# Second cross-attention: negated scores with their least value as the exponential's bias, and results added two groups ahead

## What was changed

In the diff the query eviction multiplies by -1/8, so the scores come out negated and scaled; the mask is added with a factor of -10 in place of 10. VectorE takes the least value of each row and head in place of the greatest, the subtraction is gone, and ScalarE's Exp computes exp(-s + least) with scale -1 and the least value as its per-partition bias. A bias holds one value for each partition, so the one Exp becomes four, one for each tile and head. AHEAD goes from 3 to 2. In VectorE's list `norm(G + 2)` moves from behind the subtraction to the end of the round; both parts of `add_result`, `statistics` and `aggregate` now stand in one round ahead of it. In ScalarE's list `deviation(G + 2)` moves from ahead of the `aoT` eviction to behind the Exps, directly ahead of `xk(G + 2)`. TensorE's and GpSimd's lists are not touched.

```diff
--- before.py
+++ after.py
@@ -716,7 +716,7 @@
 
 
     NG, NB, K = GROUPS, 4, N.top
-    AHEAD = 3
+    AHEAD = 2
     with ExitStack() as ctx:
         sb = lambda name, shape, dt=F32: ctx.enter_context(nc.sbuf_tensor("a1_" + name, shape, dt))
         ps = lambda name, shape: ctx.enter_context(nc.psum_tensor("a1_" + name, shape, F32))
@@ -731,7 +731,7 @@
         hide = sb("hide", [P, 2, 2, S])
         xn = sb("xn", [P, 2, C])
         xnT, qT = sb("xnT", [P, GT]), sb("qT", [P, 2, GT])
-        mx = sb("mx", [P, 2, H1])
+        least = sb("least", [P, 2, 2, H1])
         pr = sb("pr", [P, 2, 2, H1, S])
         prT = sb("prT", [P, 2, P])
         rec = sb("rec", [P, 2, H1])
@@ -746,8 +746,8 @@
         var_done, log_ready, rstd_ready = sem("var_done"), sem("log_ready"), sem("rstd_ready")
         hide_ready, passed = sem("hide_ready"), sem("passed")
         xn_ready, xk_done, xnT_ready, kx_ready = sem("xn_ready"), sem("xk_done"), sem("xnT_ready"), sem("kx_ready")
-        qv_done, qv_ready, s_done, h_done, mx_done = (sem(n) for n in ("qv_done", "qv_ready", "s_done", "h_done", "mx_done"))
-        d_ready, p_ready, t_done, prT_ready, o_done = (sem(n) for n in ("d_ready", "p_ready", "t_done", "prT_ready", "o_done"))
+        qv_done, qv_ready, s_done, h_done, least_done = (sem(n) for n in ("qv_done", "qv_ready", "s_done", "h_done", "least_done"))
+        p_ready, t_done, prT_ready, o_done = (sem(n) for n in ("p_ready", "t_done", "prT_ready", "o_done"))
         rec_done, ao_ready, aoT_done, aoT_ready, y_done = (sem(n) for n in ("rec_done", "ao_ready", "aoT_done", "aoT_ready", "y_done"))
         x_done, st_done = sem("x_done"), sem("st_done")
         block = ctx.enter_context(nc.Block(no_gpsimd_drain=True))
@@ -827,10 +827,9 @@
                 for k in range(K):
                     add_result(k, G, G, 0)
                 statistics(G, G % 2)
-                if G == 2:
-                    norm(0, 0)
-                    norm(1, 1)
                 aggregate(G, G % 2)
+            norm(0, 0)
+            norm(1, 1)
 
             def body(i):
                 for g in range(NB):
@@ -844,40 +843,34 @@
                         for u in range(2):
                             hb = hide[:, g % 2, u, :].rearrange("p (a k) -> p a k", a=1).broadcast_to([P, H1, S])
 
-                            last = dve.scalar_tensor_tensor(pr[:, g % 2, u, :, :], hb, 10.0, scores[:, u], ALU.mult, ALU.add)
+                            last = dve.scalar_tensor_tensor(pr[:, g % 2, u, :, :], hb, -10.0, scores[:, u], ALU.mult, ALU.add)
                         last.then_inc(h_done, 1)
                     if within(G, NG):
                         dve.wait_ge(h_done, G + 1)
-                        dve.tensor_reduce(mx[:, :, :], pr[:, g % 2, :, :, :], AX.X, ALU.max).then_inc(mx_done, 1)
-                    if within(G, NG):
-                        dve.wait_ge(mx_done, G + 1)
-                        flat = lambda t: t.rearrange("p u h k -> p (u h) k")
-                        dve.tensor_tensor(flat(pr[:, g % 2, :, :, :]), flat(pr[:, g % 2, :, :, :]),
-                                          mx[:, :, :].rearrange("p u (h a) -> p (u h) a", a=1).broadcast_to([P, 2 * H1, S]), ALU.subtract).then_inc(d_ready, 1)
-                    if within(G + 2, NG):
-                        norm(G + 2, g % 2)
+                        dve.tensor_reduce(least[:, g % 2, :, :], pr[:, g % 2, :, :, :], AX.X, ALU.min).then_inc(least_done, 1)
                     if within(G + AHEAD, NG):
-                        add_result(0, *coming)
+                        for k in range(K):
+                            add_result(k, *coming)
                     if within(G - 2, NG):
                         if needed(G - 1):
                             dve.wait_ge(y_done, G - 1)
                         t = bass.ds(2 * (G - 2), 2)
                         dve.tensor_tensor(R.x[:, t, :], ps_y[:, 0:GT].rearrange("p (u c) -> p u c", u=2), R.x[:, t, :], ALU.add).then_inc(x_done, 1)
                     if within(G + AHEAD, NG):
-                        for k in range(1, K):
-                            add_result(k, *coming)
+                        statistics(G + AHEAD, g % 2)
                     if within(G - 1, NG):
                         if needed(G):
                             dve.wait_ge(o_done, G)
                         dve.reciprocal(rec[:, :, :], out_cols[:, :, P:P + H1]).then_inc(rec_done, 1)
+                    if within(G + AHEAD, NG):
+                        aggregate(G + AHEAD, g % 2)
+                    if within(G - 1, NG):
                         if needed(G):
                             dve.wait_ge(rec_done, G)
                         for u in range(2):
                             rb = rec[:, u, :].rearrange("p (h a) -> p h a", a=1).broadcast_to([P, H1, D1])
                             last = dve.tensor_tensor(ao[:, u, :, :], out_cols[:, u, 0:P].rearrange("p (h d) -> p h d", h=H1), rb, ALU.mult)
                         last.then_inc(ao_ready, 1)
-                    if within(G + AHEAD, NG):
-                        statistics(G + AHEAD, (g + AHEAD) % 2)
                     if within(G - 2, NG):
                         if needed(G - 1):
                             dve.wait_ge(x_done, G - 1)
@@ -885,7 +878,7 @@
                         for u in range(2):
                             dve.bn_stats(R.stats[:, 2 * (G - 2) + u, :], R.x[:, 2 * (G - 2) + u, :]).then_inc(st_done, 1)
                     if within(G + AHEAD, NG):
-                        aggregate(G + AHEAD, (g + AHEAD) % 2)
+                        norm(G + AHEAD, g % 2)
             rounds(dve, body, NG // NB)
             body(NG // NB)
 
@@ -908,7 +901,7 @@
 
             def qv(G, g):
                 act.wait_ge(qv_done, G + 1)
-                act.activation(qT[:, g % 2, :], ps_qv[:, 0:GT], ACT.Copy)
+                act.activation(qT[:, g % 2, :], ps_qv[:, 0:GT], ACT.Copy, scale=-(D1 ** -0.5))
                 for h in range(H1):
                     rows = slice(h * S, (h + 1) * S)
                     last = act.activation(vx[rows, g, :, h * D1:(h + 1) * D1],
@@ -936,8 +929,6 @@
                     G, m = NB * i + g, g % 2
                     if within(G, NG):
                         masks(G, g, i)
-                    if within(G + 2, NG):
-                        deviation(G + 2, m)
                     if within(G - 2, NG):
                         if needed(G - 1):
                             act.wait_ge(aoT_done, G - 1)
@@ -949,8 +940,13 @@
                     if within(G + 1, NG):
                         qv(G + 1, (g + 1) % NB)
                     if within(G, NG):
-                        act.wait_ge(d_ready, G + 1)
-                        act.activation(pr[:, m, :, :, :], pr[:, m, :, :, :], ACT.Exp, scale=D1 ** -0.5).then_inc(p_ready, 1)
+                        act.wait_ge(least_done, G + 1)
+                        for u in range(2):
+                            for h in range(H1):
+                                last = act.activation(pr[:, m, u, h, :], pr[:, m, u, h, :], ACT.Exp, scale=-1.0, bias=least[:, m, u, h:h + 1])
+                        last.then_inc(p_ready, 1)
+                    if within(G + AHEAD, NG):
+                        deviation(G + AHEAD, m)
                     if within(G + 2, NG):
                         xk(G + 2, m)
             rounds(act, body, NG // NB)
```

## The computation

```python
# rows of x after the first experts: y = sum over the two chosen experts of weight * expert output
x = x + y
xn = _layernorm(x)                                     # mean and variance over 128 channels
q = (xn @ Wq).reshape(B, N, H, D).transpose(0, 2, 1, 3)
kv = (context @ Wkv).reshape(B, M, 2, H, D).transpose(2, 0, 3, 1, 4)
k, v = (kv[0], kv[1])
attn = jnp.einsum('bhnd,bhmd->bhnm', q, k) * SCALE     # SCALE = 64 ** -0.5
attn = jnp.where(mask[:, None, :, :], attn, -jnp.inf)
attn = jax.nn.softmax(attn, axis=-1)
out = jnp.einsum('bhnm,bhmd->bhnd', attn, v)
x = x + out.transpose(0, 2, 1, 3).reshape(B, N, C) @ Wo
```

## The kernel as it stood

| what | value |
|---|---|
| median of 3 runs | 934.32 us (934.2 to 935.04) |
| profiled execution: time | 935.1 us |
| profiled execution: span | 933.4 us |
| busy share of the span: PE / DVE / ACT / POOL | 86% / 70% / 62% / 56% |
| first and last mask-and-score addition (L847, 64 of them) | start at 526.7 and 686.8 us |

### Its profile

The page is one execution under the profiler, slowest core; times in us unless marked ns, Lnnn a source line. Parts: engine busy times, 40 slices in busy tenths (PEclk is TensorE's granted clock), DMA queues, the critical chain, the costliest instruction groups (busy, mean ns, idle before and its releaser), DMA issues. The chain is left out here.

```text
span 933.4 us, 27567 instructions
## 1 busy us (share of the span) xinstructions
PE 802.1 (86%) x9492; PEld 665.9 (71%) x9492; DVE 652.7 (70%) x2179; ACT 576.5 (62%) x1341; POOL 523.1 (56%) x645
## 2 busy tenths in 40 slices
PE   2799999999989949999992588787859999889996
PEld 1577777777777738999982355555538988779996
DVE  5678888888888826688453599998963677445554
ACT  2689898898888525666662577777757642123332
POOL 5012156655665666747655777777200566647777
PEclk9999999999999759999997799999998999989999
DMA  6010111111111823554432233323113224254531
GB/s 234 24 36 28 34 52 63 57 64 63 60 60 48 278 79 129 188 160 132 132 115 78 67 84 80 82 76 84 42 40 126 74 102 146 97 182 142 144 119 46
DMA packets 71572, 89.74 MB, mean 96 GB/s; under 512 B 23808, under 2 KB 54021, under 8 KB 70944
## 3 DMA queue, kind: packets, MB, share of 16 engines
q1 hardware_dynamic: 52864, 48.45, 17.6%
q0 software_dynamic: 17152, 39.36, 12.3%
q10 hardware_dynamic: 1440, 0.43, 0.2%
HBM read 50.47 MB, written 34.03 MB: 91 GB/s over the span
## 5 line engine op out<-in xcount | busy, mean ns | idle before, releaser
L777 POOL DMA_INDIRECT a_got<-f_rows_out,f_pos_out x128 | 123.1, 962 | 41.5 <-issue 35.3
L1184 POOL DMA_INDIRECT f_rows_in<-f_xn_all,f_pos_i x104 | 101.5, 976 | 37.7 <-issue 28.2
L1971 POOL DMA_INDIRECT out<-f1e_y,f1e_ids x72 | 76.9, 1068 | 34.8 <-DVE f1e_y L2011 20.0
L1184 POOL DMA_INDIRECT f_rows_in<-f1r_xn_all,f_pos_i x60 | 57.6, 960 | 56.5 <-DVEq L1255 32.1
L394 DVE TENSOR_REDUCE a_mx<-a_ps_s 128x16 f32<-128x1024 f32 x64 | 77.7, 1214 | 15.4 <-PE a_ps_s L614 15.4
L627 PE MATMUL a_ps_t<-ident,a_pr 128*128 128x128 f32 x512 | 77.4, 287 | 11.9 <-ACT a_both L564 6.9
L1824 ACT ACTIVATE f0e_hT<-f0e_ps_h,f0e_w 128x256 f32<-128x256 f32 (+1 forms) x160 | 63.8, 450 | 38.4 <-PE f0e_ps_h L1882 38.4
L627 PEld LDWEIGHTS a_ps_t<-ident,a_pr 128*128 128x128 f32 x512 | 57.0, 145 | 33.9 <-ACT a_pr L527 19.5
L534 ACT ACTIVATE a_prT<-a_ps_t 128x512 f32<-128x512 f32 x128 | 69.5, 595 | 18.2 <-PE a_ps_t L627 18.2
L1882 PE MATMUL f0e_ps_h<-f0e_xT,f0e_w 128*128 128x256 f32 (+1 forms) x320 | 78.0, 367 | 2.4 <-ACT f0e_xT L1792 1.7
L402 DVE TENSOR_TENSOR a_pr<-a_ps_s,a_mx 128x1024 f32<-128x1024 f32 x64 | 78.4, 1225 | 2.2
(11 more groups left out here) (349 smaller groups left out, 2043.6 us busy)
## 6 DMA issues: line engine op xcount, KB each, us to landing
f1e_x<-f_rows_in SPq DMA_DIRECT2D x32, 272.0 KB, 2.8
f0e_x<-f_rows_in SPq DMA_DIRECT2D x64, 128.0 KB, 2.4
f_rows_out<-f0e_y POOLq DMA_DIRECT2D x64, 128.0 KB, 2.2
f_w<-in_f_w SPq DMA_DIRECT2D x16, 257.0 KB
x_sb<-in_x SPq DMA_DIRECT2D x4, 1024.0 KB, 6.0
ctxT<-in_ctxT SPq DMA_DIRECT2D x32, 128.0 KB, 5.2
a_kx<-a_kb SPq DMA_DIRECT2D x128, 32.0 KB
a_ctxT<-in_ctxT SPq DMA_DIRECT2D x32, 128.0 KB
```

Of the source, the lines that this page charges most:

```text
L777: pool.indirect_dma_start(got[:, n, k, :], None, N.rows_out[:, :], bass.IndirectOffsetOnAxis(ap=N.pos_out[:, k, t:t + 1], axis=0)).then_in ...
L1184: pool.indirect_dma_start(N.rows_in, bass.IndirectOffsetOnAxis(ap=N.pos_i[:, k, t:t + 1], axis=0), self.row(t), None).then_inc(self.sent, 16)
L1971: pool.indirect_dma_start(rows_of_out, bass.IndirectOffsetOnAxis(ap=ids[:, n, u:u + 1], axis=0), y[:, n, u, :], None, bounds_check=B * S - ...
```

## Measured

New time over old: 1.1041, so slower.

| | before | after |
|---|---|---|
| median | 934.68 us (934.2 to 936.4, 4 runs) | 1032.95 us (1029.38 to 1034.85, 4 runs) |
| profiled execution: time / span | 935.1 / 933.4 us | 1029.38 / 1027.7 us |
| first and last mask-and-score addition start | 526.7 and 686.8 us | 520.3 and 781.1 us |
| mean round, from 32 query evictions | 5.19 us | 8.42 us |

The changed kernel takes 1.1041 times as long (95% interval 1.1019 to 1.1063), 98 us more. All of it lies in the changed stage: between the two profiled executions, which differ by 94 us, the stretch from its first gather to the next stage's first VectorE work grew by 95.6 us, from 195.0 us (500.6 to 695.63) to 290.6 us (498.9 to 789.48). The mean round is the time from the first to the last query eviction, divided by 31: (778.4 - 517.3) / 31 = 8.42 us.

The account below looks back on a forecast made before the run. ScalarE's list plus a TensorE round trip bounds the kernel: 5.22 + 0.7 + 1.6 + 0.1 = 7.6 us a round, +71 us over 29 or 30 rounds, +1 for the last, -5 at the start: 1001 us, range 982 to 1030.

Parts of the forecast that it names:

- the new wait: ScalarE, between making rstd and evicting the same group's transposes, waits for VectorE and TensorE: 1.6 us more a round.
- the term for TensorE's clock: TensorE's granted clock in the changed stage: a fall was named as a risk lengthening its pieces, with no time added.
- Step 1: Changed stage, 5.22 us a round: VectorE's subtraction is not on the pacing ring, so its removal buys little by itself.
- the ring of ScalarE's list and a trip to TensorE: ScalarE's list plus one round trip to TensorE sets the 5.22 us round, 1.15 us of it ScalarE waiting.
- Step 2: ScalarE's softmax: four Exps with a bias need about 1.15 us against 0.42 us for one, adding 0.7 us a round.
- Step 3: ScalarE waits 1.6 us more a round for normalisation, transposes and projection; VectorE's list may add 0.1 us.
- The three handovers: Passing work between ScalarE, VectorE and TensorE after rstd, counted inside the 1.6 us of new wait.
- Step 4: Start of the stage: two groups ahead let the first normalisation start after 8 gathers, not 12, saving about 5 us.
- Step 5: TensorE, busy about half of each longer round: a fall of its granted clock was only a risk, with no time added.
- The strongest way to the other side: If the round trip were hidden and ScalarE's ring not the limit, GpSimd's gathers set 5.0 us a round: about 924 us.

## Afterwards

### Why the prediction was wrong in size

The forecast was 1001 us with a range of 982 to 1030, slower with near certainty. The measured time is 1032.95 us. The direction and the new wait in ScalarE's list were right; what failed is the term for TensorE's clock, which the sum put at nothing and which cost 31 us. In what follows a round is the work of one group, from one query eviction to the next (5.22 us before), and rstd is 1/sqrt(var).

**The main cause of the loss.** In the changed kernel ScalarE makes rstd for a group and must, as the next thing in its list, evict that same group's transposes. Between the two lie VectorE's normalisation, itself last in VectorE's list, and TensorE's transposes and projection. ScalarE waited 1.72 us there in a round at full clock, 65.3 us in all; before it was 7.9 us. With rstd and the normalisation put back to early places, results added three groups ahead again, and the new softmax kept, the kernel took 953.01 us; with both in their new places and two groups ahead it took 1032.95. So the late places of these two steps account for about 80 us of the 98, and the new softmax for the rest (955.03 us with the softmax alone, 19 us above its kernel before). That comparison also changes the groups ahead from two to three. But with three groups ahead either late place by itself still cost much: 1000.1 us with only the normalisation late, 1068.48 us with only rstd late, in one run each.

**Step 1: the ring of ScalarE's list and a trip to TensorE sets the pace, and taking away VectorE's subtraction buys little.** Right. With the softmax alone the round grew by just what ScalarE got: 5.22 + (1.06 - 0.42) = 5.86 us expected, 5.87 measured. VectorE was busy for 127 of 140 us in mid-stage before, more than any other engine, and was still not the engine whose time counted. The subtraction was not taken away by itself in any run.

**Step 2: four Exps with a bias add 0.7 us.** Right, a little high: 1.06 us for four against 0.42 for one is 0.64. The forecast took four times 0.282 us, the time of a two-column activation, and here two errors partly cancel: one piece of 64 columns takes 0.336 us, but four end within 1.06 us, so they start (1.06 - 0.336) / 3 = 0.24 us apart and overlap by 0.095. The Trainium skill, in "ScalarE: Activation LUTs", section "What ACT_TABLE_LOAD costs", says that each per-partition operand adds about 93 ns and that activations behind each other overlap by about as much. The trace agrees on the overlap, 95 ns, and nearly on the operand: the smallest activation takes 282 ns with a bias and 204 without, 78 ns apart.

**Step 3: the new wait is 1.6 us a round, and VectorE's list adds 0.1.** Right in the sum, 1.7 against 1.72 us, with some luck in the split. In a full-clock round VectorE waited 0.57 us for rstd, so its list added nothing. The three handovers, put at 0.13 us, took 0.26: 0.16 from rstd to the normalisation, 0.06 on to TensorE and 0.04 back to ScalarE. But VectorE's list lay only just behind. With rstd alone put early the wait fell just to 1.42 us and the round to 7.27; with the old softmax and the new order, VectorE waited only 3.7 us in all for rstd, so its list had come level with ScalarE's, and the time was still 1020.94 us. The round at full clock was forecast at 7.6 us and measured at 7.56.

**Step 4: the start is 5 us earlier.** Right: the time from the first gather to the first mask-and-score addition was 26.1 us before and 21.4 after.

**Step 5: TensorE's clock stays at its full level, with a fall named only as a risk and priced at nothing. This step failed.** The granted clock of the changed kernel from 540 to 680 us was 0.80, against 1.00 before. TensorE, which was busy for 113 of these 140 us before and had no pause ahead of its transposes in mid-stage, now idled for about 2.96 us there in each round, and the clock fell to its lower level (1.2 in place of 2.4 GHz) again and again: in 12 of 26 mid-stage rounds the transposes took 0.69 us in place of 0.44. In such rounds the key projection took 1.06 us in place of 0.60, ScalarE waited for it 2.39 us in place of 1.72, and for the value projection 2.34 us in place of 1.15 in the slowest of them, and the mean over all rounds was 8.42 us and not 7.56. With three matmuls of no use put into that idle time, the clock was 1.00, ScalarE's wait stayed at 1.72 us, and the kernel took 1001.95 us: the 1001 us of the forecast, 31 us under the changed kernel. The Trainium skill, "TensorE: Matmul & The Clock Gate", section "HAM oscillation — how this bites in real kernels", describes a kernel that falls back to half rate at each wait and warms up again behind it. The trace agrees in kind, with a wait of 2.96 us for another engine here in place of a DMA, and with the fall in about every second round and not in each.

The 98 us thus divide, by differences of medians, into about 19 for the Exps, 47 for the new order, two groups ahead, at full clock (1001.95 less 955.03), and 31 for the clock that the order costs. The parts depend on what they are added to: with the old softmax the new order cost 85 us (1020.94 us in one run), so the two halves of the change, each by itself, cost 105 us together and not 98.

The strongest way to the other side, about 924 us with the trip hidden and the gathers setting the pace, did not come about: all 32 evictions of transposes in the changed kernel show the wait. Nor would hiding the trip have been enough, as ScalarE's list stayed the limit: with rstd and the normalisation early the wait was 7.0 us in all, and the kernel took 953.01 us.

### What to carry to other kernels

When an operation moves in one engine's list, write down its whole chain through the other engines and look where that chain comes back: if it comes back to the very next entry of the list that it started from, the whole trip is added to every round, however idle the engines look. Then look at what the longer round does to TensorE: how much longer it idles in each round. Here one idle stretch of 2.96 us a round was enough to lose the full clock in about every second round, and the kernel then paid on every TensorE piece of the ring. Price both cases, and let the range hold both. And taking work from the engine with the most busy time bought nothing here, where the ring runs through another one that the same change gives more.

### What the runs showed of the hardware that was not expected

Idle stretches of 2 to 3 us in each round were enough to bring TensorE's granted clock down. From 540 to 680 us, with the idle time ahead of the transposes in a full-clock round beside it: the changed kernel with three needless matmuls a round had 1.47 us and a granted clock of 1.00; with only rstd early it had 2.24 us and 0.90; the changed kernel itself 2.96 us and 0.80. But the length of this one stretch doesn't put the kernels in order by itself: with only the normalisation early it was 2.5 to 3.5 us and the clock 0.69, with a second pause of 0.2 to 1.3 us a round ahead of the transposes of the attention output, and in the new order with the old softmax it was 2.3 to 3.2 us and the clock 0.80. These are kernels with different rounds; how the clock is decided was not measured.

Needless work on an engine can pay: 1.56 us of unused matmuls in each round, in time that TensorE would have idled away, made the kernel 31 us faster.
